# Attention's second normalisation: roots on GpSimd, scaling on ScalarE, the indirect transfers spread over the step

**Profiler page.** One profiled execution on the slowest core, in us unless ns is written; L12 is line 12 of the kernel. 1 busy time (PEld: TensorE's weight loads), 2 busy tenths in 40 slices (PEclk: granted clock), 3 DMA queues, 4 the chain that ended last, 5 costly groups with the idle time before them and its releaser, 6 DMA issues.

```text
span 773.7 us, 25821 instructions
## 1 busy us (share of the span) xinstructions
PE 560.2 (72%) x9796; PEld 471.8 (61%) x9812; DVE 607.6 (79%) x1920; ACT 307.8 (40%) x755; POOL 426.0 (55%) x642
## 2 busy tenths in 40 slices
PE   0264089999955788788888878887863699999910
PEld 0263078899943566566666666675653488888810
DVE  6966977777735889999999899999975687777734
ACT  1131134455422445555444444455521245555500
POOL 8667878800123346666667667664455255665520
PEclk9999999999986899999999799998966599999965
DMA  8611135323310000000011111100000243333257
GB/s 232 218 44 50 58 104 165 105 83 90 85 54 20 26 16 23 22 27 27 24 30 30 30 31 30 30 26 13 10 22 22 56 120 103 85 85 85 71 146 200
DMA packets 66461, 52.20 MB, mean 67 GB/s; under 512 B 7493, under 2 KB 58949, under 8 KB 66343
## 3 DMA queue, kind: packets, MB, share of 16 engines
q1 hardware_dynamic: 57704, 32.78, 15.5%
q0 software_dynamic: 8640, 17.78, 7.3%
HBM read 27.38 MB, written 23.15 MB: 65 GB/s over the span
## 4 chain that ended last, share of the span: by engine, by line
PE 44%; DVE 38%; POOL 5%; issue 5%; DMA 3%; ACT 2%; SPq 1%; POOLq 0%; DVEq 0%
PE psum L1546 5%; PE psum L1568 5%; PE psum L1569 4%; PE psum L1567 4%; PE psum L1548 4%; PE psum L1547 4%; DVE w1f L1007 4%; DVE mx L959 3%; DVE w1f L965 3%; PE psum L1457 2%; DVE krow L982 2%; PE psum L1476 2%; PE psum L1535 2%; PE psum L1511 2%; DVE qrow L982 2%
## 5 line engine op out<-in xcount | busy, mean ns | idle before, releaser
L1198 DVE SCALAR_TENSOR_TENSOR rl<-psum,rh 128x512 f16<-128x512 f32 x156 | 104.7, 690 | 42.8 <-ACT rh L836 41.4
L1568 PE MATMUL psum<-w2l,rh 128*128 x624 | 115.7, 219 | 0.0
L1569 PE MATMUL psum<-w2h,rl 128*128 x624 | 115.7, 219 | 0.0
L836 ACT ACTIVATE rh<-psum 128x512 f16<-128x512 f32 x156 | 93.2, 597 | 51.3 <-PE psum L1548 46.9
L1567 PE MATMUL psum<-w2h,rh 128*128 x624 | 113.5, 219 | 0.0
L688 POOL DMA_INDIRECT result_rows<-ysb,y_row x78 | 74.7, 958 | 54.0 <-DVE ysb L1215 41.5
L1546 PE MATMUL psum<-gh,w1h 128*128 128x256 f16 x312 | 87.2, 279 | 14.8 <-DVE gl L1193 13.1
L1548 PE MATMUL psum<-gh,w1l 128*128 128x256 f16 x312 | 86.8, 278 | 0.0
L1547 PE MATMUL psum<-gl,w1h 128*128 128x256 f16 x312 | 86.8, 278 | 0.0
L629 POOL DMA_INDIRECT dispatch_rows<-xn,slot_i x64 | 62.7, 980 | 43.6 <-ACT xn L822 25.6
L629 POOL DMA_INDIRECT first_rows<-xn,slot_i x64 | 71.0, 1110 | 24.1 <-issue 18.6
(11 more groups left out here) (243 smaller groups left out, 1468.3 us busy)
## 6 DMA issues: line engine op xcount, KB each, us to landing
xg<-dispatch_rows SPq DMA_DIRECT2D x39, 130.0 KB
xg<-first_rows SPq DMA_DIRECT2D x39, 128.0 KB
expert_rows<-ysb SPq DMA_DIRECT2D x39, 128.0 KB, 1.9
xn<-result_rows SPq DMA_DIRECT2D x32, 128.0 KB, 2.8
xres<-in_L_attn_x_dram SPq DMA_DIRECT2D x4, 512.0 KB, 6.3
w1f<-in_L_ffn_W_dram SPq DMA_DIRECT2D x1, 2048.0 KB, 8.6
w_last<-in_L_ffn_W_dram SPq DMA_DIRECT2D x1, 2048.0 KB, 14.6
out_dram<-xres SPq DMA_DIRECT2D x4, 512.0 KB, 3.5
```

The source lines that it names most:

```text
L836: nc.scalar.activation(rh[:, u, 2 * h:2 * h + 2, :], z[2 * u + h].rearrange("p (j s) -> p j s", s=SLOT_T), ACT.Relu).then_inc(rh_done, 1)
L1198: nc.vector.scalar_tensor_tensor(out=rl[:, u, 2 * h:2 * h + 2, :].rearrange("p j s -> p (j s)"), in0=z[2 * u + h], scalar=0.0, in1=rh[:, u ...
L1568: nc.tensor.matmul(o, rh[:, u, j, a], wl, start=False, stop=False)
L1569: last = nc.tensor.matmul(o, rl[:, u, j, a], wh, start=False, stop=(j == HC - 1))
```

**Starting point.**

| | before |
|---|---|
| median of 3 runs (lowest, highest) | 771.81 us (771.6, 772.84) |
| profiled execution, its own time | 775.47 us |
| profiled execution, span of the trace | 773.7 us |
| VectorE busy | 607.6 us, 79% of the span |
| GpSimd busy | 426.0 us, 55% |
| ScalarE busy | 307.8 us, 40% |
| TensorE matmuls busy | 560.2 us, 72% |
| chain of work that ended last | PE 44%, DVE 38%, POOL 5%, issue 5%, DMA 3%, ACT 2% |

**Task.**

```python
x = x + 0.5 * ffn(layernorm(x))        # 8 experts, 2 chosen for each token
x = x + attention(layernorm(x))        # 16 heads, window of +-16, token 0 global
x = x + 0.5 * ffn(layernorm(x))
def layernorm(x):                      # over the 128 features, eps 1e-5
    return (x - mean(x)) / sqrt(var(x) + eps)
```

**Modification.** VectorE takes only mean and variance (a `bn_aggr` for each tile). GpSimd computes the root of the variance with `pow` and one Newton round, and a bias of minus mean times root; all operands are whole tiles of constants. ScalarE normalises, one activation for each tile with scale and bias from columns. On ScalarE this stands ahead of the copy of the weighted sum. Of the four gathers two move ahead of the products `k0`, `q0`, and the last of the four scatters moves behind the next step's roots. The integer guess and its three rounds stay for the first experts' norm.

```diff
 def attention_step(...):                 # GpSimd
     if project or route:
-        norms(i, par(i, odd), project, route)
+        roots(i, project, route)
+    if 0 <= i - 3:
+        scatter(1, i - 3, 1 - par(i, odd), 3, 4)
     if finish:
...
+    if 0 < i + 3 < B:
+        gather(i + 3, 0)
     if project:
...
     if 0 < i + 3 < B:
-        gather(i + 3)
+        gather(i + 3, 1)
     if route:
-        scatter(1, i - 2, par(i, odd))
+        scatter(1, i - 2, par(i, odd), 0, 3)
...
+def roots(i, project, route):
...
+    pool.wait_ge(aggr_done, i + 2)
+    link(to(v_eps, mv[:, :, 1], c_eps, ALU.add))
+    link(to(m_less, mv[:, :, 0], c_less, ALU.mult))
+    settle()
+    link(to(v_root, v_eps, c_root, ALU.pow))
+    link(to(v_half, v_eps, c_half, ALU.mult))
+    settle()
+    link(to(v_sq, v_root, v_root, ALU.mult))
+    settle()
+    link(to(v_newton, v_sq, v_half, ALU.mult))
+    settle()
+    link(to(v_newton, v_newton, c_three, ALU.add))
+    settle()
+    link(to(v_rstd, v_root, v_newton, ALU.mult))
+    settle()
+    to(m_bias, m_less, v_rstd, ALU.mult).then_inc(rstd_done, 1)
...
 def attention_step(...):                 # ScalarE
...
+    if project or route:
+        norms(i, par(i, odd), project, route)
+    if finish:
         act.wait_ge(o_full, i)
         nc.scalar.copy(o_sb[:, :], ob[:, 0:MT_AT + NM]).then_inc(ob_done, 1)
...
+def norms(i, u, project, route):
+    act.wait_ge(rstd_done, i + 2)
...
+    for out, n, at, width, done in parts:
+        for t in range(NT_B):
+            last = nc.scalar.activation(out[:, t, 0:width], xres[:, n * NT_B + t, 0:width], ACT.Identity,
+                                        bias=m_bias[:, at + t:at + t + 1], scale=v_rstd[:, at + t:at + t + 1])
+        last.then_inc(done, 1)
...
 def norms(i, u, project, route):         # VectorE
...
-    stats_to_scale(slice(0 if project else NT_B, 2 * NT_B if route else NT_B), i + 3, last)
+    dve.wait_ge(stats_done, i + 2)
+    for t in range(0 if project else NT_B, 2 * NT_B if route else NT_B):
+        last = nc.vector.bn_aggr(mv[:, t, :], stats[:, t, :])
+    last.then_inc(aggr_done, 1)
```

More of the change, by code:

```diff
@@ L124, in macaron_kernel @@
         y_row = sb("y_row", [P, 2, SH], I32)
-        held, idle, warm = sb("held", [P, 1]), sb("idle", [P, 1]), sb("warm", [P, 1])
+        warm = sb("warm", [P, 1])
+        mv = sb("mv", [P, 2 * NT_B, 2])
+        v_eps, v_half, v_root, v_sq, v_newton, v_rstd, m_less, m_bias = (
+            sb(n, [P, 2 * NT_B]) for n in ("v_eps", "v_half", "v_root", "v_sq", "v_newton", "v_rstd", "m_less", "m_bias"))
+        c_eps, c_root, c_half, c_less, c_three = (
+            sb(n, [P, 2 * NT_B]) for n in ("c_eps", "c_root", "c_half", "c_less", "c_three"))
         gh, gl = sb("gh", [P, 2, SLOT_T], F16), sb("gl", [P, 2, SLOT_T], F16)
@@ L234, in macaron_kernel @@
         fetched, add_chain, added = [sem(f"fetched{u}") for u in range(YG)], sem("add_chain"), sem("added")
-        tagged, centred = sem("tagged"), sem("centred")
+        tagged = sem("tagged")
+        stats_done, aggr_done, root_chain, rstd_done = (
+            sem(n) for n in ("stats_done", "aggr_done", "root_chain", "rstd_done"))
         fetched_last = [sem(f"fetched_last{u}") for u in range(LAST_U)]
@@ L257, in macaron_kernel @@
         LN_LINKS = 1 + 7 + 3 + 3 * NEWTON
+        ROOT_LINKS = 8
         ROUTE_LINKS = 12
@@ L491, in _ @@
             nc.gpsimd.memset(ones[:, :], 1.0).then_inc(masks_chain, 1)
+            for a, v in ((c_eps, EPS), (c_root, -0.5), (c_half, -0.5), (c_less, -1.0), (c_three, 1.5)):
+                nc.gpsimd.memset(a[:, :], v).then_inc(masks_chain, 1)
             nc.gpsimd.memset(maskb[:, :, :], 0.0).then_inc(masks_chain, 1)
-            n[0] = 8
-            pool.wait_ge(masks_chain, 8)
+            n[0] = 13
+            pool.wait_ge(masks_chain, 13)
             s16 = strip16[:, :, :].rearrange("p g h -> p (g h)")
@@ L591, in merge @@
                 nc.gpsimd.tensor_tensor(att[:, :, :], att[:, :, :], t2[:, :, :], ALU.add).then_inc(att_done, 1)
[L593 to L616, removed]
@@ L618, in scatter, with link, settle, to @@
-            def scatter(ffn, m, u):
+            def roots(i, project, route):
+                k = [(i + 1) * ROOT_LINKS]
+                at = slice(0 if project else NT_B, 2 * NT_B if route else NT_B)
+                def link(ins):
+                    ins.then_inc(root_chain, 1)
+                    k[0] = k[0] + 1
+                def settle():
+                    pool.wait_ge(root_chain, k[0])
+                def to(out, a, b, op):
+                    return nc.gpsimd.tensor_tensor(out[:, at], a[:, at], b[:, at], op)
+                pool.wait_ge(aggr_done, i + 2)
[14 more added lines that the diff above has]
+                to(m_bias, m_less, v_rstd, ALU.mult).then_inc(rstd_done, 1)
@@ L620, in scatter @@
+            def scatter(ffn, m, u, first, end):
                 if ffn == 0:
@@ L624, in scatter, with gather @@
                     pool.wait_ge(tagged, m + 1)
[L625 to L634, removed]
+                for t, k in [(t, k) for t in range(W[ffn]) for k in range(TOPK)][first:end]:
+                    to, width = rows_in(ffn)
+                    n = m * W[ffn] + t
+                    pool.indirect_dma_start(
+                        to, bass.IndirectOffsetOnAxis(ap=slot_i[:, k, n:n + 1], axis=0),
+                        row_of(ffn, m, u, t, k)[:, 0:width], None
+                    ).then_inc(scattered[u] if ffn else group_scattered[m], 16)
+            def gather(m, k):
                 u = m % YG
                 wait_some(pool, added, m - YG + 1)
[L638 to L643, removed]
+                for t in range(UT):
+                    n = m * UT + t
+                    pool.indirect_dma_start(yg[:, u, k, t, :], None, y1,
+                                            bass.IndirectOffsetOnAxis(ap=y_at_i[:, k, n:n + 1], axis=0)
+                                            ).then_inc(fetched[u], 16)
             def place_results():
@@ L695, in _ @@
             for m in range(UNITS[0]):
-                scatter(0, m, m % 2)
+                scatter(0, m, m % 2, 0, TOPK * W[0])
             place_results()
@@ L699, in _ @@
                 pool.wait_ge(rows_stored[u], 16 * ((TILES + 1 - u) // 2))
-            gather(0)
+            for k in range(TOPK):
+                gather(0, k)
             batches(pool, attention_step)
+            scatter(1, B - 1, (B - 1) % 2, 3, 4)
             tiles(tile_step)
@@ L774, in attention_step @@
                     turned_output(i)
+            def norms(i, u, project, route):
+                b, m = i + 1, i - 2
+                act.wait_ge(rstd_done, i + 2)
+                if project:
+                    wait_some(act, aT_full, b)
+                if route:
+                    wait_some(act, scattered[u], scattered_by(m, u))
+                parts = [(axn, b, 0, D, aln_done)] * project
+                parts += [(xn[:, u * W[1]:(u + 1) * W[1], 0, :], m, NT_B, D - 1, ln_done)] * route
+                for out, n, at, width, done in parts:
[3 more added lines that the diff above has]
+                    last.then_inc(done, 1)
             def values(b, u, finish):
@@ L942, in norms @@
                 if project:
-                    nc.vector.tensor_scalar(idle[:, :], mean[:, 0:1], 0.0, None, ALU.mult)
-                    last = batch_stats(b, 0)
+                    batch_stats(b, 0).then_inc(stats_done, 1)
                 else:
                     dve.wait_ge(res_done, m + 1)
-                    last = batch_stats(m, NT_B)
+                    batch_stats(m, NT_B).then_inc(stats_done, 1)
                 if route and project:
                     dve.wait_ge(beside_done, m + 1)
-                stats_to_scale(slice(0 if project else NT_B, 2 * NT_B if route else NT_B), i + 3, last)
+                dve.wait_ge(stats_done, i + 2)
+                for t in range(0 if project else NT_B, 2 * NT_B if route else NT_B):
+                    last = nc.vector.bn_aggr(mv[:, t, :], stats[:, t, :])
+                last.then_inc(aggr_done, 1)
             def softmax_in(i):
```

**Effect.** Run time stayed within half a per cent, up by 0.43%.

The changed kernel took 775.26 us (median of 9 runs, 774.18 to 778.13), the kernel before in the same comparison 772.84 us. The ratio is 1.0043 (95% interval 1.0024 to 1.0061): slower, by 0.2 to 0.6%. The range forecast was 742 to 769 us.

A forecast was written before the change was run, and what follows sets the result against it. The prediction took VectorE to bound the 20.98 us attention step, with GpSimd nearly as tight. It summed 12 us over 13 full steps and 5 us at the ends, less at most 0.5 for memsets, to about 16: 756 us, range 742 to 769.

The forecast's parts named there:

- VectorE's 3 us: VectorE's chain from mean to root: removing it gives about 3 us a step, not expected in full, GpSimd being nearly as tight.
- the tags and then three scatters: On GpSimd ahead of the root: tags land at 410.41, three scatters at 0.97 us plus 0.30 issue end near 414.3.
- The roots, seven dependent stages: On GpSimd behind the scatters: 0.19 us for a tiny operation and a handover each, 2.1 us, ready near 416.5.
- the strongest way to a slower kernel: Unpriced `pow` on GpSimd: roots 2 us longer would cost 13 steps about 1.1 us each, giving about 787 us.
- ScalarE's four activations: Normalisation on ScalarE after the roots, estimated at 1.0 us, with normalised rows there near 417.5.
- The normalised rows: Output of the normalisation in a full step: there near 417.5 instead of 418.86, 1.3 us earlier.
- a gain of 0.9 a step: Counted from 1.3 us because the weighted sum's copy stands behind ScalarE's activations; 12 us over 13 full steps.
- The six steps at the ends: Steps normalising only one sequence and exposing the whole chain: about 0.8 us gained each, 5 us together.

**Why the prediction was wrong.**

The forecast was 756 us (742 to 769); 775.26 was measured. The main cause: the change took 3 us a step off VectorE, which set the attention's step at 20.99 us, and put the root and the normalisation into a ring that runs through GpSimd and ScalarE and takes 21.25 us. VectorE got 3.2 us of waiting in each step instead. Two experiments bear it out: with the roots alone put back on VectorE the time was again that of the kernel before (771.37 us, ratio 0.9977, interval 0.9947 to 1.0006), and with `pow` alone left out the step fell from 21.25 to 20.22 us, as much as the roots did, and the time to 763.29 us (ratio 0.9868).

Point by point:

- That VectorE's 3 us would not come through, since GpSimd was nearly as tight: right. With the three Newton rounds left out of the kernel before, 1.76 us less on VectorE shortened a step by 0.4 us only (20.99 to 20.6; 766.42 us).
- That the tags and then three scatters come ahead of the roots and end near 414.3: right. In the corresponding step of the changed trace the tags land at 410.48 and the last of the three scatters ends at 414.37.
- **The step that failed** is the size of the two terms that follow, the roots and ScalarE's activations. The roots, seven dependent stages, were put at 2.1 us by the price of one tiny operation; they take 3.05. The price of the other eight operations was right (0.19 to 0.22 us each, a handover of 0.07; with `pow` left out the roots took 2.02 us), but `pow` on GpSimd takes 1.04 us for four columns, and no row of before had a price for it. The prediction named this as the strongest way to a slower kernel and gave slower only 0.10.
- ScalarE's four activations were put at 1.0 us, a figure for which no row was given, and take 1.65 (0.88 and 0.77 for two each). The Trainium skill, "ScalarE: Activation LUTs", section "Rules for kernel authors", gives about 0.3 us an activation with its bias in a column, and 0.83 ns an element. By that an estimate for four of 128 elements is 1.6 us, and the trace agrees with its 1.65.
- Together the two terms were 1.6 us too small. The normalised rows were forecast 1.3 us earlier in the step than before; they came 0.2 us later, 8.83 us after the tag copy starts against 8.65. The copy of the weighted sum stands behind them, for which the prediction rightly took off 0.4 us, leaving a gain of 0.9 a step. So the head of the merge came 0.64 us later (`ahead` 9.25 us after the tag copy, against 8.61).
- The prediction left out a slack that worked in its favour. In the kernel before, the head of the merge was ready (`mden` ends at 420.42) 0.45 us ahead of VectorE (`w1f` ends at 420.87):

```profile
418.52 2.35 DVE L965 TENSOR_TENSOR w1f<-psum,mx 128x1024 f32<-128x1024 f32 x2
418.82 0.25 POOL L536 TENSOR_TENSOR ahead<-o_sb 128x32 f32<-128x32 f32 x1
...
420.17 0.25 POOL L575 TENSOR_TENSOR mden<-al,ee 128x32 f32<-128x32 f32 x1
```

So 0.64 us later at the merge cost about 0.2 us of step, near the 0.26 measured. In the prediction's terms: 0.9 us of gain, less 1.6, plus 0.45 of slack, is a loss of 0.25. Without `pow` the step was 20.22, 0.77 us under 20.99, and the time fell by 1.3%, about 10 us where 16 were forecast: the mechanism was right, and its terms were mis-sized.

- The six steps at the ends were put at 5 us. In the two traces the stretch from the first gather to the merge of the first full step is 2.3 us shorter, and that from the merge of the last full step to the last scatter 0.4: 2.7 us. The twelve steps between grew by 3.8 us (3.1 by 12 x 0.26; the rest is the net of longer steps, which both traces have). The profiled pair so differs by +1.1 us in the attention; the medians differ by +2.4.
- The order of the transfers was not the fault: with the old order the changed kernel took 808.43 us (ratio 1.0445). Nor did the other order tried on ScalarE help: with the second half of its activations behind the copies the ratio was 1.0027 (1.0007 to 1.0047), since they then stood ahead of the exponential `ee`, which is on the ring too.

What stays open: some of the twelve steps are longer in the changed trace (up to 22.65 us). That one has a mean granted TensorE clock of 0.85, so part of it ran at the lower of the two levels (1.2 GHz); those of 21.23 to 21.25 have 0.93 to 1.00, those near 21.65 have 0.92. But a step of the kernel before at 0.80 still took 20.98, and its longest, 21.87, had 0.96. No run told the clock's part apart.

**What to carry to other kernels.**

When work leaves the busiest engine, follow the ring it is put into, not the load of the engine that receives it: GpSimd was 55% busy, and the 1.03 us that `pow` added behind its scatters were 1.03 us of the step. Price every operation that moves on the engine that will run it; an operation without a row (here `pow`) needs a measurement before it is put at the price of its neighbours. If the same saving is wanted, shorten the loaded engine's own chain first, and take transfers that can start early out of the ring: with the three Newton rounds left out of the kernel before (a rougher root), the time was 766.42 us, and with the transfers spread as well 760.17.

**What the runs showed of the hardware.**

`pow` on GpSimd takes 1.04 us for 128 x 4 elements and 0.73 us for 128 x 2, while add and multiply take 0.18 to 0.22 us for either. Between these two sizes `pow` grows by about 0.16 us for each column, and the others hardly at all.
